# Products of ones and a rebuilt order of work in an eight-core hybrid network kernel

## The diff under test

- The products of ones read a constant that stands at the start instead of a tile that GpSimd fills. Of the 24, 16 stand in the front and the two first attentions and 8 around attention 3; after it there are 31 in the front and attention 1 and 5 around attention 3.
- Input norm: only a core's own channels are loaded; the partner channel's statistics come by a shuffle within VectorE. Epsilon enters as one more entry of the statistics, so the addition behind each `bn_aggr` is gone. The second group norm multiplies statistics by member signs, sums them in one matmul and aggregates them with one `bn_aggr`.
- The convolution weights are scaled per rank on ScalarE by `alpha * rstd`, in four pieces, instead of multiplied on GpSimd and scaled in one piece. The pack loads are cut and ordered anew.
- `centred_weights` moves from ahead of the first query to behind the first scores. The gate and bias weights move from attention 2 to attention 1. The second mixture's expert products move from attention 2 into the first mixture, and VectorE copies them out.
- `projected(0)`, `projected(1)`, the gate of pass 0 and several copies change place; `mix_hidden` is split into two parts.

The diff, cut to its core:

```diff
-            moving = zeros[:, :].unsqueeze(1).to_broadcast([128, 4, 128])
+            one = nc.const_aps.tensor(1.0, [128, 1], BF16)
             for _ in range(count):
-                pe.matmul(bank(at), zeros[:, :], moving, start=True, stop=True, skip_group_check=True)
+                pe.matmul(bank(at), one.to_broadcast([128, 128]), one.to_broadcast([128, 512]), start=True, stop=True, skip_group_check=True)
 
...
         def ln_moments(dve, ch, i, h):
-            ch.step(dve.bn_stats(st[:, i, h, :], tokens(i, h)))
+            ch.step(dve.bn_stats(st[:, i, h, 0:2 * TUPLE], tokens(i, h)))
             ch.done()
-            ch.step(dve.bn_aggr(mv[:, i, h, :], st[:, i, h, :]))
-            ch.done()
-            dve.tensor_scalar(lvar[:, i, h, 0:1], mv[:, i, h, 1:2], TWICE_EPS if i == 3 else LN_EPS, None, ALU.add).then_inc(n.mv[i], 1)
...
-        WARM = {"start": 7, "masks": 2, "variance": 2, "moments": 1, "group": 2, "first_scores": 1, "first_values": 1,
-                "second_scores": 1, "third_scores": 2, "third_probabilities": 1, "third_values": 3, "third_turned": 1, "third_query": 1}
+        WARM = {"start": 13, "masks": 2, "variance": 3, "convolved": 1, "group": 4}
         MASK_BANKS = (1, 2, 3, 5)
-        FILLS = 10
+        FILLS = 15
         block = nc.Block()
...
-            sp.dma_start(Xg[:, 0:HW], a["x"][:, 0:HW]).then_inc(ld.x, 16)
-            sp.dma_start(Xg[:, HW:], a["x"][:, HW:2 * HW]).then_inc(ld.partner, 16)
+            sp.dma_start(Xg[:, :], a["x"][:, 0:HW]).then_inc(ld.x, 16)
+            sp.dma_start(packs["conv"][:, :], a["conv"]).then_inc(load["conv"], 16)
+            sp.dma_start(packs["front"][:, :], a["front"]).then_inc(load["front"], 16)
+            sp.dma_start(packs["attn1"][:, :], a["attn1"]).then_inc(load["attn1"], 16)
             sp.dma_start(packs["ident"][:, :], a["ident"]).then_inc(load["ident"], 16)
-            sp.dma_start(packs["attn1"][:, :], a["attn1"]).then_inc(load["attn1"], 16)
             sp.dma_start(packs["attn1v"][0:C, :], a["attn1v"][0:C, :]).then_inc(load["attn1v"], 16)
+            sp.dma_start(packs["bias"][:, :], a["bias"]).then_inc(load["bias"], 16)
             sp.dma_start(packs["attn2"][:, :], a["attn2"]).then_inc(load["attn2"], 16)
             for r in range(2):
...
+            gp.wait_ge(s.gn1_mv, 1)
+            gp.wait_ge(s.fills, FILLS)
+            gp.tensor_tensor(rstd0[:, :], mv0[:, 1:2], nhalf[:, 0:1], ALU.pow).then_inc(s.gn1_rstd, 1)
             gp.wait_ge(load["conv"], 16)
-            gp.tensor_tensor(conv_a[:, :, :], part("conv", "m1").rearrange("p (j o) -> p j o", j=NJ),
-                             part("conv", "alpha").unsqueeze(2).to_broadcast([128, NJ, C]), ALU.mult).then_inc(s.conv_a, 1)
-            gp.wait_ge(s.gn1_var, 1)
-            gp.wait_ge(s.fills, FILLS)
-            gp.tensor_tensor(rstd0[:, :], var0[:, :], nhalf[:, 0:1], ALU.pow).then_inc(s.gn1_rstd, 1)
+            gp.wait_ge(s.gn1_rstd, 1)
+            gp.tensor_scalar(conv_g[:, :], part("conv", "alpha"), rstd0[:, 0:1], None, ALU.mult).then_inc(s.conv_g, 1)
...
-            pe.wait_ge(s.gn1_var, 1)
+            pe.wait_ge(s.gn1_mv, 1)
             keep_warm(pe, 0, WARM["variance"])
...
-            pe.wait_ge(s.conv_w, 1)
             for j in range(NJ):
+                pe.wait_ge(s.conv_w, j + 1)
                 pe.wait_ge(s.xm, j + 1)
                 for h in range(HALF):
...
+            pe.matmul(bank(5)[:, 0:MEMBERS * 2 * TUPLE], ones[0:1, :], eps_row[0:1, :, :, :].rearrange("p m t k -> p (m t k)"),
+                      start=True, stop=False, skip_group_check=True)
+            keep_warm(pe, 0, WARM["convolved"])
             pe.wait_ge(load["attn1v"], 16)
             pe.matmul(bank(7)[:, 0:C], part("attn1v", "wv1")[0:C, :], part("attn1v", "wo1")[0:C, 0:C], start=True, stop=True).then_inc(s.wvo_ps, 1)
             pe.matmul(bank(6)[:, 0:1], part("attn1v", "wo1")[0:C, :], part("attn1v", "bv1")[0:C, :], start=True, stop=True).then_inc(s.wvo_ps, 1)
-            keep_warm(pe, 0, WARM["moments"])
-            pe.wait_ge(s.gn2_mv, 2)
-            pe.matmul(bank(5)[:, 0:2 + CONTRASTS], part("ident", "groupavg"), mv1[:, :], start=True, stop=True).then_inc(s.gn2_ps, 1)
-
-            pe.wait_ge(load["attn2"], 16)
...
                 to, start = w1_at(l, e)
+                if l == 0:
+                    pe.wait_ge(ld.w1_2, 32)
+                    pe.wait_ge(s.cent, 2)
+                    if e == 0:
+                        pe.wait_ge(s.b1T, 1)
+                    if e == 2:
+                        pe.wait_ge(s.wc, 1)
+                if l == 1 and e == 0:
+                    pe.wait_ge(ld.w1_3, 32)
+                    pe.wait_ge(s.turn_lng, 2)
+                    pe.wait_ge(b.ex, 3)
+                if l == 1 and e == 2:
+                    pe.wait_ge(s.w1[1], 1)
...
+            keep_warm(pe, 0, WARM["group"])
+            keep_warm(pe, 0, 2)
+            first_query()
+            first_keys()
+            keep_warm(pe, 5, 3)
+            bias_products()
+            keep_warm(pe, 5, 3)
+            first_v()
+            first_scores()
+            centred_weights()
+            first_base()
+            first_weights(0, 0)
+            first_weights(0, 1)
+            first_turned(0)
+            first_turned(1)
+            first_weights(0, 2)
+            first_values(0)
+            first_weights(0, 3)
+            first_values(1)
+            second_tokens(0)
+            mask_first(0)
+            second_tokens(1)
+            second_projected(0)
+            second_projected(1)
+            mask_first(3)
+            mask_first(1)
+            mask_first(2)
+            second_turned(0)
+            second_turned(1)
+            second_scores(0)
+            mask_second()
+            second_scores(1)
             with_maxima(0)
             turned_masks(0)
             turned_scores(0)
             with_maxima(1)
-            pe.wait_ge(b.ex, 1)
-            pe.wait_ge(load["late"], 16)
-            pe.wait_ge(s.cent, 2)
-            pe.matmul(bank(PROJ_BANK)[:, 0:C], part("late", "wq3")[0:C, :], part("late", "wk3")[0:C, :], start=True, stop=True)
-            at = columns("late", "wg2").start
-            pe.matmul(bank(PROJ_BANK)[0:C, C:C + 2 * E], less0[0:C, :], packs["late"][0:C, at:at + 2 * E], start=True, stop=False, skip_group_check=True)
-            pe.matmul(bank(PROJ_BANK)[0:C, C:C + E], ident[0:1, 0:C], part("late", "bg2")[0:1, :], start=False, stop=True, skip_group_check=True)
-            at = columns("late", "b1_2").start
-            pe.transpose(bank(PROJ_BANK)[0:2 * E * CH, PX:2 * PX], packs["late"][:, at:at + 2 * E * CH], ident).then_inc(s.wg_ps, 1)
             valued(0, 0)
             turned_masks(1)
             turned_scores(1)
-            pe.wait_ge(ld.w1_3, 32)
-            pe.wait_ge(s.turn_lng, 2)
-            for e in range(EP):
-                first_weights(1, e)
-            pe.wait_ge(s.wg, 1)
-            pe.wait_ge(s.b1T, 1)
             projected(0)
             valued(1, 0)
+            pe.wait_ge(b.t, 1)
+            pe.matmul(bank(PROJ_BANK)[:, 0:C], part("late", "wq3")[0:C, :], part("late", "wk3")[0:C, :], start=True, stop=True).then_inc(s.wqk3_ps, 1)
             valued(1, 1)
-
-
-            def outputs(k, step):
-                for r in range(2):
-                    mix_outputs(pe, k, step, r)
-
             mix_turn(pe, 0)
+            first_weights(1, 0)
             mix_logits(pe, 0)
-            mix_hidden(pe, 0, 0)
-            mix_hidden(pe, 0, 1)
+            mix_hidden(pe, 0, 0, 0)
+            mix_hidden(pe, 0, 0, 1)
+            mix_hidden(pe, 0, 1, 0)
+            first_weights(1, 1)
             projected(1)
+            mix_hidden(pe, 0, 1, 1)
+            mix_outputs(pe, 0, 0, 0)
             mix_gates(pe, 0)
-            outputs(0, 0)
+            mix_outputs(pe, 0, 0, 1)
             mix_outputs(pe, 0, 1, 0)
             mix_turn(pe, 1)
             mix_outputs(pe, 0, 1, 1)
+            mix_logits(pe, 1)
+            mix_hidden(pe, 1, 0, 0)
             mix_fold(pe, 0, 0)
-            mix_logits(pe, 1)
-            mix_hidden(pe, 1, 0)
             mix_fold(pe, 0, 1)
-            mix_hidden(pe, 1, 1)
+            mix_hidden(pe, 1, 0, 1)
+            first_weights(1, 2)
+            first_weights(1, 3)
+            mix_outputs(pe, 1, 0, 0)
+            mix_hidden(pe, 1, 1, 0)
             mix_gates(pe, 1)
-            outputs(1, 0)
             third_turn(pe, 0)
+            mix_hidden(pe, 1, 1, 1)
+            third_projected(pe, 0)
+            mix_outputs(pe, 1, 0, 1)
             mix_outputs(pe, 1, 1, 0)
-            third_projected(pe, 0)
             mix_outputs(pe, 1, 1, 1)
+            keep_warm(pe, 2, 1)
             third_scores(pe, 0)
+            keep_warm(pe, 2, 1)
             mix_fold(pe, 1, 0)
             mix_fold(pe, 1, 1)
-            keep_warm(pe, HID_BANK, WARM["third_scores"])
             third_probabilities(pe, 0)
...
             third_values(pe, 0)
```

(191 more changed lines are left out.)

362 lines of the change are left out of this document (192 added, 170 removed).

## What the kernel has to compute

```python
x = x + conv(gn(x))            # einsum('bchw,ocr,rhw->bohw', x, mat1*Alpha, mask), rank 8
x = x + attn1(gn(x))           # one head over 64 channels, softmax over keys, with biases
t = tokens(x)                  # 256 tokens of 64
t = t + attn2(ln(t))           # 8 heads, 4 KV heads, rope, causal
t = t + moe2(ln(t))            # 8 experts, top 2, gelu(x@W1+b1)@W2+b2, hidden 256
t = t + attn3(ln(t))           # one head, causal
t = t + moe3(ln(t))            # as moe2, with a layer norm inside and a gain per expert
# gn: 32 groups, eps 1e-5;  ln over the 64 channels, eps 1e-5
```

## Where the time went without the edit

| | before |
|---|---|
| time, median of 3 (range) | 88.46 us (86.53 to 89.15) |
| the profiled execution's own time | 85.97 us |
| its span, slowest core (core 2) | 84.2 us |
| spans of the eight cores | 79.1 to 84.2 us |
| mean granted TensorE clock of the cores | 0.875 to 0.979 |
| PE busy | 72.7 us (86%), 668 matmuls |
| DVE / ACT / POOL busy | 36.5 / 31.8 / 19.5 us |
| chain that ended last | PE 52%, issue 27%, DVE 9%, POOL 8% |
| products of ones (L231) | 24, 10.3 us, 536 ns mean |

### Its profile

The page is one execution under the profiler, slowest core; times in us unless marked ns, Lnnn a source line. Parts: engine busy times, 40 slices in busy tenths (PEclk is TensorE's granted clock), DMA queues, the critical chain, the costliest instruction groups (busy, mean ns, idle before and its releaser), DMA issues.

```text
span 84.2 us, 1720 instructions; the slowest of 8 cores (79.1 to 84.2 us)
## 1 busy us (share of the span) xinstructions
PE 72.7 (86%) x668; PEld 48.8 (58%) x668; DVE 36.5 (43%) x134; ACT 31.8 (38%) x72; POOL 19.5 (23%) x54
## 2 busy tenths in 40 slices
PE   5996999999979996999579099994999899899970
PEld 2231895645537653565368078893774388689750
DVE  0283042132733484340592612275267757558051
ACT  0702021335250416209947220156811049825800
POOL 7207009710220000000470400005002450650200
PEclk9999999999975999659995555599999999999999
DMA  1889999700000000000000000000000000000000
GB/s 27 146 211 184 231 228 243 261 27 0 0 0 0 0 0 0 8 4 0 4 6 2 0 12 0 0 0 0 0 8 0 0 0 0 0 0 8 16 0 16
DMA packets 2100, 3.45 MB, mean 41 GB/s; under 512 B 580, under 2 KB 1580, under 8 KB 2092
## 3 DMA queue, kind: packets, MB, share of 16 engines
q1 hardware_dynamic: 1872, 3.20, 16.6%
q10 hardware_dynamic: 156, 0.14, 0.7%
q0 software_dynamic: 64, 0.01, 0.2%
HBM read 3.26 MB, written 0.07 MB: 40 GB/s over the span
## 4 chain that ended last, share of the span: by engine, by line
PE 52%; issue 27%; DVE 9%; POOL 8%; ACT 1%; DVEq 0%; POOLq 0%; ACTq 0%
PE PS L383 11%; PE PS L301 9%; POOL ln_rstd L244 3%; PE PS L404 3%; PE PS L231 3%; PE PS L357 3%; PE PS L659 3%; PE PS L627 2%; DVE ln_st L235 2%; PE PS L275 2%; DVE ln_mv L237 1%; POOL m_spread L351 1%; PE PS L479 1%; PE PS L284 1%; DVE ln_var L239 1%
## 5 line engine op out<-in xcount | busy, mean ns | idle before, releaser
L244 POOL TENSOR_TENSOR ln_rstd<-ln_var,nhalf 128x1 f32<-128x1 f32 x8 | 4.4, 552 | 43.6 <-DVE ln_var L239 43.6
L231 PE MATMUL PS<-zeros 128*128 128x512 bf16 x24 | 10.3, 536 | 1.0 <-POOL zeros L532 1.0
L383 PE MATMUL PS<-m_hid,w 128*64 128x128 f32 x128 | 10.7, 317 | 0.0
L301 PE MATMUL PS<-m_xT,wc 64*128 64x128 f32 x128 | 10.5, 296 | 0.0
L308 ACT ACTIVATE m_hid<-PS 128x512 f32<-128x512 f32 x16 | 8.8, 592 | 4.2 <-PE PS L301 4.2
L383 PEld LDWEIGHTS PS<-m_hid,w 128*64 128x64 f32 x128 | 8.2, 158 | 1.6 <-issue 1.1
L301 PEld LDWEIGHTS PS<-m_xT,wc 64*128 64x128 f32 x128 | 9.0, 198 | 0.1
L393 DVE SCALAR_TENSOR_TENSOR m_tmp<-PS,pack_late,m_gb 128x128 f32<-128x128 f32 x16 | 4.9, 346 | 8.6 <-PE PS L383 6.3
L357 PE MATMUL PS<-pack_ident,m_spread 128*128 128x128 f32 x16 | 3.1, 323 | 3.6 <-POOL m_spread L351 3.6
L231 PEld LDWEIGHTS PS<-zeros 128*128 128x128 bf16 x24 | 2.5, 121 | 4.3 <-issue 2.9
L1056 DVE TENSOR_REDUCE b_turned<-PS 128x8 f32<-128x1024 f32 (+1 forms) x2 | 3.5, 1760 | 3.0 <-PE PS L735 2.6
(11 more groups left out here) (194 smaller groups left out, 126.5 us busy)
## 6 DMA issues: line engine op xcount, KB each, us to landing
w<-in_w_dram SPq DMA_DIRECT2D x4, 256.0 KB, 8.3
w<-in_w_dram SPq DMA_DIRECT2D x2, 512.0 KB, 10.7
Xg<-in_x_dram SPq DMA_DIRECT2D x2, 128.0 KB, 2.9
pack_attn<-in_attn_dram SPq DMA_DIRECT2D x1, 240.0 KB, 7.0
pack_late<-in_late_dram SPq DMA_DIRECT2D x1, 180.0 KB, 9.1
pack_ident<-in_ident_dram SPq DMA_DIRECT2D x1, 161.5 KB, 4.5
pack_conv<-in_conv_dram ACTq DMA_DIRECT2D x1, 130.0 KB, 4.7
pack_attn<-in_attn_dram SPq DMA_DIRECT2D x1, 97.5 KB, 4.6
```

Of the source, the lines that this page charges most:

```text
L231: pe.matmul(bank(at), zeros[:, :], moving, start=True, stop=True, skip_group_check=True)
L244: gp.tensor_tensor(lrstd[:, i, h, 0:1], lvar[:, i, h, 0:1], nhalf[:, 0:1], ALU.pow).then_inc(n.rstd[i], 1)
L301: last = pe.matmul(bank(HID_BANK + 2 * step + r)[:, PX * i:PX * i + PX], wc1[l][half_rows(r), e, 128 * c:128 * c + 128], xpT[half_rows(r), ...
L383: last = pe.matmul(y_at(p)[half_rows(i), :], w2[l][:, e, c, :], hid[:, k, CH * e + c, :], start=(c == 0), stop=(c == CH - 1), skip_group_c ...
```

## Forecast, written ahead of the run

TensorE's in-order queue was taken as the bound, waits giving it about half the span, busy 86%. Minus 3 (front and attention 1), 2, 1 and 1 sum to minus 7: 88.5 to about 81.5 us, range 77.5 to 85.8.

## Measured

New time over old: 0.8812, so faster.

The changed kernel takes 77.03 us, the median of 4 runs (76.35 to 77.18). The kernel before stands at 88.08 us (86.53 to 89.15, 4 runs). The ratio is 0.8812 with a 95% interval of 0.8485 to 0.9139: faster by 11.05 us in the medians.

The account below looks back on a forecast made before the run.

Parts of the forecast that it names:

- The step that failed: Clock granted at 0.50 from 44 to 54 us: a denser front need not remove it, so nothing was counted for it.
- the six products and the centred weights: Moved into attention 1, they give back nearly 1 us there, about what the faster pace saves.
- The front: Fast pace before the convolution, projection from 14.65 to near 11.5 us; front and attention 1 together minus 3 us.
- The expert products and the gates: 1.94 us of products leave the first residual's path, most of the 2.20 us gate wait goes, products return there: minus 2.
- everything behind attention 1: Expert products and gates minus 2 us, six norms minus 1, turned tokens and masks minus 1.
- the shorter norms: Six norms in series lose one 0.15 us step each: minus 1 us.
- the masks: Turned tokens and masks no longer stand behind weight copies: minus 1 us.
- The strongest way to the other side: 13 cold products hold masks back 2 us, denser front brings second long 0.50 stretch costing 4 us: about 89 us.

## Review

### Why the prediction was right in its direction and too small

The forecast was 88.5 minus 7, 81.5 us with a range of 77.5 to 85.8 and 0.90 for faster. Measured were 77.03 us, 0.5 us below the range as a time. The ratio 0.8812 of the 88.46 us that the forecast started from is 77.95 us, just inside it. The forecast named the right stages, and the gain was 4 us larger.

**The main cause has two parts that need each other.** The rebuilt order takes away waits in which TensorE stood idle, 3.7 us between 34 and 50 us on core 0, and the stretches at half clock that all eight cores had there are gone with them. And four products of ones more in the wait ahead of the first query keep the clock in attentions 1 and 2. With two products instead of six in that wait, and nothing else changed, the kernel took 86.19 instead of 77.03 us, which is only 2 to 3 us less than the kernel before. With 17 products taken out of the front and attention 1 of the new order, which leaves 14 where the old kernel had 16, it took 83.0 us, 5.3 us less than the kernel before beside it. With 17 products of ones added to the old order, the old kernel took 87.09 instead of 88.34 us. So the order without the full set of products gave 2 to 5 us, the products without the order 1.25 us, and both together 11.05 us.

**The step that failed: the clock was counted as nothing.** The forecast read the stretch at 0.50, the 1.2 GHz level, from 44 to 54 us, and said that a denser front need not remove it. The front did not; the order behind it did. In both traces of the old order, with and without the added products, all eight cores have a stretch at 0.50 between 34 and 50 us. In the six traces of the new order no core falls there, also where the expert products stand in attention 2 again. Core 0 of the kernel before fell at 46 us, 1 us behind a wait of 2.20 us at the gates. This wait is gone, and TensorE is busy for 16.00 of the 16 us where it was busy for 12.28. That the waits are the reason is read from these traces; no run put one of them back alone. The slowest core sets the metric, so every stretch counts in full.

Core 0 went from 79.4 to 71.4 us. Less the 1.7 us that its own stretch at 0.50 cost, 6.3 us are left for the order and the faster front, close to the 7 of the forecast. The rest of the 11.05 us, nearly 5 us, is the clock. Both figures are estimates, from one core in one execution of each kernel.

**What was missed in the diff.** The old order did real work in the wait for the second norm: the matmuls of the centred weights stood between the group matmul and the first query. The new order takes them out of this wait and puts them behind the first scores. That opens a hole of 1.03 us ahead of the first query when two products stand in it, and 0.15 us with six. The forecast priced the six products and the centred weights as time given back, and did not ask what now stood in the hole. In the execution that was profiled with two products, four of eight cores fell to half clock within 1 us of the end of this hole and stayed there to beyond 30 us. One with this stretch alone took 80.2 us where a core of the same execution without it took 71.1 us. Of these 9.1 us, 1.0 us was there before the hole. The other four cores had the same hole and kept their clock; why stays open. With 17 products fewer, all eight cores had it and all fell. In the old order with products added, the wait ahead of the fall was another one: the two cores that waited 1.03 and 1.96 us ahead of the convolution fell, and the six that waited 0.80 us or less did not.

The Trainium skill, in "TensorE: Matmul & The Clock Gate", section "What's actually happening", says that "the default state is throttled, and activity releases the throttle". The start of the traces agrees: two products in a row take 1.04 us early in the old kernel and 0.61 us later. Behind the hole activity did not release it soon: a core that fell stayed at 0.50 from 13 to 30 us with TensorE busy for 16.9 of these 17 us. The same page of the Trainium skill, in "HAM oscillation — how this bites in real kernels", warns of waits inside a kernel that put the array back to the slow clock. The waits of its example are several times longer; here 1.03 us did so in four of eight cores of one execution and left the others alone.

**The front: forecast 3, measured 1.7.** On core 0 the first query starts 2.4 us earlier (14.29 to 11.88), and on the mean of the eight cores 2.5 us, where the forecast had 3.1. Attention 1 then gives back 0.7 us on core 0. The forecast had the added work there balanced by the faster pace. Taking the six products among keys and values out again brought the time from 77.03 to 75.94 us, so about 1 us of the front's gain was spent on products that held nothing.

**The expert products and the gates: forecast 2, of 4 us behind attention 1.** The forecast gave 4 us to everything behind attention 1. Attention 2 gained 3.2 us and the first mixture 2.9 us on core 0, together 6.1 us. Less the 1.7 us of clock that is 4.4 us, so the sum of these terms was about right. Putting the expert products alone back into attention 2, with the gates in their new place, made the kernel 79.06 us, 2.0 us worse. On core 0 only 1.0 us of that came behind the first query, where these products can act. The 2.20 us wait at the gates is gone as well. How much belongs to the gates, the shorter norms, the masks or the projection of the second half was not run apart.

**The strongest way to the other side came only in part.** It had 13 cold products hold the masks back by 2 us, and a second long stretch at 0.50. The mask matmuls start at 5.15 to 6.40 us, where in the old kernel they started at 4.08 in all cores, so they were held back by 1.1 to 2.3 us. The convolution came no later for it, at 7.33 to 8.62 instead of 7.80 to 8.88. With seven products at the start the kernel took 76.55 us, 0.5 us less, which the spread of the runs does not tell from nothing; but its four quickest cores queried at 9.98 to 10.35 us, over 1 us ahead of any core of the changed kernel. A late stretch at 0.50 is there in two of eight cores. It costs 4.0 us (75.4 against 71.4 us), in place of those between 34 and 50 us.

### What to carry to other kernels

When work is moved out of a wait, look at what is left in it. Here a hole of 1 us in TensorE's queue cost about eight times its length in the microseconds behind it, in the half of the cores whose clock fell after it, and the slowest core sets the time. Fill the waits ahead of dense stretches, with real work first and with products nobody reads where there is none, and test each group of them alone: here four were worth 9.2 us, six others cost about 1 us, and six at the start took nothing off the slowest core. Compare the cores of one profile by span and granted clock before reading any stage, as they hold the experiment with and without the fall side by side. Before comparing one core across two kernels, take off what it was ahead or behind before the edit could act: that halved the price of the expert products here.
